# Pair products of a recommender layer: the first load split by rows over two queues

## The diff under test

The first load (fields 0 to 7 of the first row of each partition) becomes two loads of 64 partitions each. SyncE issues the lower half, ScalarE the upper half, ahead of its two copies of w. Each half has a semaphore of its own, and the three engines that waited for the first load wait for both.

```diff
-            sp.dma_start(x_sb[:, 0:early], x_rows[:, 0:early]).then_inc(x_first_early_landed, DMA_DONE)
+            sp.dma_start(x_sb[0:P // 2, 0:early], x_rows[0:P // 2, 0:early]).then_inc(x_first_early_landed[0], DMA_DONE)
             sp.dma_start(x_sb[:, early:row], x_rows[:, early:row]).then_inc(x_first_late_landed, DMA_DONE)
...
-            pool.wait_ge(x_first_early_landed, DMA_DONE)
+            for landed in x_first_early_landed:
+                pool.wait_ge(landed, DMA_DONE)
...
-            pe.wait_ge(x_first_early_landed, DMA_DONE)
+            for landed in x_first_early_landed:
+                pe.wait_ge(landed, DMA_DONE)
...
+            act.dma_start(x_sb[P // 2:P, 0:early], x_rows[P // 2:P, 0:early]).then_inc(x_first_early_landed[1], DMA_DONE)
             for h, landed in enumerate(w_landed):
                 act.dma_start(w_twice[h * dim:(h + 1) * dim, :], w).then_inc(landed, DMA_DONE)
...
-            dve.wait_ge(x_first_early_landed, DMA_DONE)
+            for landed in x_first_early_landed:
+                dve.wait_ge(landed, DMA_DONE)
             dve.wait_ge(x_first_late_landed, DMA_DONE)
```

More of the change, by code:

```diff
@@ L101, in rec_pair_products @@
         w_landed = [sem("w_landed0"), sem("w_landed1")]
-        x_first_early_landed = sem("x_first_early_landed")
+        x_first_early_landed = [sem("x_first_early_landed0"), sem("x_first_early_landed1")]
         x_first_late_landed = sem("x_first_late_landed")
```

## The program it belongs to

```python
# inputs: (512, 40, 64) f32, w: (64, 64) f32
PAIR_I, PAIR_J = np.triu_indices(40, k=1)          # 780 pairs
xw = jnp.einsum('bfd,de->bfe', inputs, w)
p = xw[:, PAIR_I, :] * inputs[:, PAIR_J, :]
return p.reshape(B, -1)                            # (512, 49920) f32
```

## Baseline

| what | value |
|---|---|
| time, median of 3 runs | 254.03 us (253.84 to 254.19) |
| profiled execution, its own time | 253.84 us |
| span in its trace | 252.5 us |
| VectorE busy | 218.9 us (87%) |
| DMA over the span | 107.52 MB, mean 426 GB/s |
| chain that ended last: VectorE / DMA | 81% / 11% |
| first product starts | 6.34 us |
| first store issued | 13.29 us |

### Its profile

The page is one execution under the profiler, slowest core; times in us unless marked ns, Lnnn a source line. Parts: engine busy times, 40 slices in busy tenths (PEclk is TensorE's granted clock), DMA queues, the critical chain, the costliest instruction groups (busy, mean ns, idle before and its releaser), DMA issues.

```text
span 252.5 us, 787 instructions
## 1 busy us (share of the span) xinstructions
PE 61.7 (24%) x248; PEld 33.4 (13%) x248; DVE 218.9 (87%) x156; ACT 40.1 (16%) x47; POOL 10.4 (4%) x7
## 2 busy tenths in 40 slices
PE   3577486460810530026082000030000000000000
PEld 2443234320310310022040000020000000000000
DVE  0999999999999999999999999999999903999300
ACT  3332623633110330033330000021000000000000
POOL 5910000000000000000000000000000000000000
PEclk9999857975685595558679555555555555555555
DMA  7999999999999998989998999999979999989996
GB/s 273 446 417 432 445 449 401 464 416 437 443 447 402 476 442 379 491 382 498 394 483 389 449 434 402 477 398 415 517 344 436 443 454 450 453 376 447 435 428 273
DMA packets 3617, 107.52 MB, mean 426 GB/s; under 512 B 544, under 2 KB 544, under 8 KB 672
## 3 DMA queue, kind: packets, MB, share of 16 engines
q1 hardware_dynamic: 3456, 107.48, 98.7%
q10 hardware_dynamic: 160, 0.03, 0.1%
HBM read 5.28 MB, written 102.24 MB: 426 GB/s over the span
## 4 chain that ended last, share of the span: by engine, by line
DVE 81%; DMA 11%; PE 1%; issue 0%; ACT 0%; DVEq 0%
DVE products L321 81%; DMA out_dram<-products 10%; DMA x_sb<-x_dram 1%; PE first_ps L161 0%; PE xT_ps L154 0%; ACT xw_sb L235 0%; DVEq L311 0%
## 5 line engine op out<-in xcount | busy, mean ns | idle before, releaser
L321 DVE TENSOR_TENSOR products<-xw_sb,x_sb 128x2496 f32<-128x2496 f32 (+12 forms) x156 | 218.9, 1487 | 17.1 <-DMA out_dram<-products 10.7
L181 PE MATMUL xT_ps<-ident,x_stage 128*128 128x128 f32 x76 | 17.9, 411 | 59.4 <-ACT x_stage L252 59.4
L190 PE MATMUL xwT_ps<-xT_sb,w_twice 64*64 64x512 f32 x76 | 28.1, 873 | 0.0
L274 ACT COPY xw_sb<-xw_ps 128x1024 f32<-128x1024 f32 (+1 forms) x10 | 9.7, 969 | 84.9 <-DVE products L321 83.8
L181 PEld LDWEIGHTS xT_ps<-ident,x_stage 128*128 128x128 f32 x76 | 14.1, 213 | 62.1 <-ACT x_stage L252 62.1
L196 PE MATMUL xw_ps<-ident,xwT_sb 128*128 128x128 f32 x76 | 11.8, 303 | 41.0 <-ACT xwT_sb L265 41.0
L265 ACT COPY xwT_sb<-xwT_ps 128x1024 f32<-128x1024 f32 (+1 forms) x10 | 9.7, 970 | 43.4 <-PE xwT_ps L190 43.4
L196 PEld LDWEIGHTS xw_ps<-ident,xwT_sb 128*128 128x128 f32 x76 | 9.1, 153 | 53.2 <-ACT xwT_sb L265 53.2
L252 ACT COPY x_stage<-x_sb 128x1024 f32<-128x1024 f32 (+1 forms) x10 | 10.1, 1005 | 0.0
L259 ACT COPY xT_sb<-xT_ps 128x1024 f32<-128x1024 f32 (+1 forms) x10 | 9.8, 978 | 1.2 <-PE xT_ps L181 1.2
L147 POOL MEMSET products<- 128x11500 f32 x1 | 9.7, 9682 | 2.1 <-DMA x_sb<-x_dram 2.1
(11 more groups left out here) (3 smaller groups left out, 0.3 us busy)
## 6 DMA issues: line engine op xcount, KB each, us to landing
out_dram<-products SPq DMA_DIRECT2D x1, 6688.0 KB, 23.0
out_dram<-products SPq DMA_DIRECT2D x1, 6496.0 KB, 26.0
out_dram<-products SPq DMA_DIRECT2D x1, 6336.0 KB, 18.5
out_dram<-products SPq DMA_DIRECT2D x1, 6272.0 KB, 21.9
out_dram<-products SPq DMA_DIRECT2D x1, 6144.0 KB, 19.3
out_dram<-products SPq DMA_DIRECT2D x1, 6048.0 KB, 17.3
out_dram<-products SPq DMA_DIRECT2D x1, 5600.0 KB, 24.7
out_dram<-products SPq DMA_DIRECT2D x1, 5504.0 KB, 16.2
```

Of the source, the lines that this page charges most:

```text
L181: last = nc.tensor.transpose(xT_ps[:, k, :], x_stage[:, k * P:(k + 1) * P], ident[:, :])
L190: last = nc.tensor.matmul(xwT_ps[d_rows, k:k + BANK // P, :], w_twice[d_rows, :], xT_sb[d_rows, k:k + BANK // P, :], start=True, stop=True)
L274: nc.scalar.copy(xw_sb[:, at * dim:(at + count) * dim].rearrange("p (k c) -> p k c", c=P), xw_ps[:, 0:count // PAIR, :]).then_inc(xw_ready, 1)
L321: last = nc.vector.tensor_tensor(products[:, at:at + later * dim].rearrange("p (j e) -> p j e", e=dim), xw_sb[:, xw_at:xw_at + dim].unsque ...
```

## A guess before measuring

It took the stores, which keep the DMA engines full almost to the end, and VectorE's just-in-time chunks as the bound. VectorE's 2.9 us delay, with 0.4 us slack, adds about 2.5 to 254.0: 256.5 us, range 254.2 to 258.0.

## Measured

Change in run time: +0.73%.

The changed kernel takes 255.82 us (median of six, 255.71 to 256.44); the kernel before, on the same chip, 254.11 us (median of six). The ratio is 1.0073, with a 95% interval of 1.0063 to 1.0083: slower by 1.7 us. The profiled execution is the slowest of the six, 256.44 us with a span of 254.9 us; the spans of the others are 254.3 to 254.5 us. Its 2.4 us over the span of before are therefore some 0.5 us more than usual.

A forecast was written before the change was run, and what follows sets the result against it.

The forecast's parts named there:

- The half load saves little: First load of x, now two halves: loading half as much per transfer was said to gain little; no size given.
- The first copy of w lands near 7.3 us: ScalarE's queue: behind the half of x, the copy lands near 7.3, not 3.7 us; VectorE's first product starts 2.5 us late.
- The second copy comes 1.4 to 3.2 us late at its product: ScalarE's queue, now third: the copy lands at 9 to 11 us, so VectorE's second product starts 1.4 to 3.2 us late.
- VectorE is 2.9 us late: VectorE as a whole, after both copies of w: 2.5 to 3.2 us late, taken as 2.9 us.
- the slack: DMA engines' stores: work in reserve lets VectorE be late by an estimated 0.4 us without opening a gap.
- a lead of 2.8 us: Stores: the next was issued at about 51.0 us, the 4160 KB store landed at 53.8; so hardly any work in reserve.
- The sum: Whole kernel: VectorE's 2.9 us delay opens a store gap of about 2.5 us, never won back; 254.0 + 2.5 = 256.5 us.
- The strongest way to the other side: Copies of w pass between large rows, only 0.5 us later, absorbed by slack: 254.0 us; chance of within 0.2% was 17%.

## Afterwards

### Why the prediction was nearly right

The main cause of the measured loss of 1.7 us is the later issue of the copies of w. ScalarE issued the first of them at 1.34 in place of 0.73 us and so no longer ahead of SyncE's 1024 KB load of x (1.33 us), and it landed at 8.1 in place of 3.7 us. VectorE's first product, and every chunk behind it, came 3.42 us late in the traced execution; about 1.0 us of that was hidden, the rest is time in which the DMA engines had no store to run (21 GB/s from 15 to 16 us), and it was not won back by the end. With the copies of w issued by GpSimd in the otherwise unchanged new kernel, the first of them at 1.24 us, ahead of the large load, the ratio to the kernel before was 0.9994 (0.9972 to 1.0017), and with the old loads and nothing but a small spare copy ahead of w it was 1.0082 (1.0062 to 1.0103), as much as the change's 1.0073 (1.0063 to 1.0083).

- *The half load saves little.* Right, and it even lost: the later half landed at 4.1 us, the whole load at 3.5 us. Since TensorE then waited for w until 8.24 us, that cost nothing here.
- *The first copy of w lands near 7.3 us, because it stands in the second place of ScalarE's queue.* The effect was right, the time too early by 0.8 us, and the reason wrong. With the old loads and nothing ahead of it in ScalarE's queue, but issued at 1.49 us, behind the large load (1.17 us), the copy needed 5.6 us and the kernel took 1.0047 times as long (1.0028 to 1.0066). With both halves of the first load issued by SyncE, and so the large load only at 1.96 us, the second copy of w, in second place and issued at 1.33 us, needed 3.6 us. What counts is the order against the large load, not the place in the queue. In the traced execution of the changed kernel that order was decided by 0.01 us of issue.
- *The second copy comes 1.4 to 3.2 us late at its product and may set the lateness.* It landed about 1.9 us behind the first, and its product didn't wait for it. The first copy alone sets the lateness.
- *VectorE is 2.9 us late.* It was 3.42 us in the trace, which is of the slowest execution. The forecast had 2.5 us from the first copy alone, and that copy landed 0.8 us later than it said. For the typical execution I estimate 2.7 us, from its loss of 1.7 us and the 1.0 us hidden in the traces; by that the term was about right.
- *VectorE may be late by 0.4 us at no cost (the slack).* This is the term that was off most. The prediction held a lead of 2.8 us, from the next store's issue to the landing of the one before, against the 3.0 us that a 16 KB load needs, and found next to nothing. In the traces of the four kernels whose engines ran dry near 15 us the same 4160 KB store landed after 11.5 or 11.6 us; in the changed kernel that is a lead of 1.7 us, so that 2.8 us of lead held 1.1 us of slack. With VectorE alone made late by 1.45 us the kernel lost 0.3 us.
- *The sum, 2.5 us and 256.5 us.* In the traced execution it is 3.42 - 0.98 = 2.44 us. The typical execution lost less, 1.7 us by the medians (255.82 us); its VectorE was not traced. That 2.5 us comes so near the traced 2.44 us is luck: the lateness and the slack were both set some 0.5 us too low, and the errors cancel. Against the typical loss the forecast was 0.7 us too slow, by about what the slack was set too low.
- *The strongest way to the other side: w's copies pass between the large rows at the cost of their issue, 0.5 us.* They didn't. In the kernel whose only change was that the copies were issued at 1.49 us, behind the large load, none of their packets ran from 3.5 to 5 us.

Left open: what the split load costs by itself. With w issued by GpSimd VectorE was 1.11 us late and the last store 0.67 us; with both halves on SyncE it was 1.21 and 1.29 us. In both the 4160 KB store took 12.7 us, as long as before, so they did not run dry as the changed kernel did. By 4 us their engines had moved 0.57 and 0.39 MB against 0.75 MB before. From that I estimate that all DMA work was 0.4 and 0.9 us behind (the missing bytes at 426 GB/s), whatever VectorE did. The changed kernel, with 0.56 MB by then, would be behind by about as much as the one with w on GpSimd, hidden behind its later VectorE. No run moved the large loads alone.

### What to carry to other kernels

A transfer put in front of a small one on the critical path costs more than its issue of 0.6 us if another queue's large load slips ahead in that time: look at the order of issues over all queues, not within one. Here 0.01 us decided that order, so issue the small transfer first with room to spare. When the engines are full but a producer feeds them just in time, read the slack, as it came out here, from how much longer a store takes than it would in an empty queue, not from the landing time of some small load. Splitting the first load into two halves over the same DMA engines gave no earlier landing.

### What the runs showed that was not expected

- A copy of 16 KB landed after 3.0 us when issued at 0.73 us, and after 5.6 to 6.8 us when issued at 1.30 to 1.49 us, beside the same 1024 KB load issued at 1.17 to 1.33 us. So 0.6 to 0.8 us of later issue made the landing 3.3 to 4.4 us later. A copy issued at 1.33 us ahead of that load, which came at 1.96 us, landed after 3.6 us.
- SyncE needed 0.38 us to issue the load of 128 rows of 2 KB, and 0.54 us for 64 such rows.
- Of two small loads issued by GpSimd, the one at 1.24 us, 0.11 us ahead of the large load, landed 3.8 us after its issue, and the one at 1.9 us, behind it, after 6.1 us. ScalarE's, 0.01 us behind the large load in the changed kernel, took 6.8 us.
